# Layer 1's half-empty bank as one burst over all row groups, with later weight loads and a new order of steps

**Trace summary.** One profiled execution on the slowest core, in us unless ns is written; L12 is line 12 of the kernel. 1 busy time (PEld: TensorE's weight loads), 2 busy tenths in 40 slices (PEclk: granted clock), 3 DMA queues, 4 the chain that ended last, 5 costly groups with the idle time before them and its releaser, 6 DMA issues.

```text
span 1157.0 us, 16550 instructions
## 1 busy us (share of the span) xinstructions
PE 894.3 (77%) x7176; PEld 204.0 (18%) x7176; DVE 527.1 (46%) x495; ACT 280.3 (24%) x214; POOL 427.0 (37%) x452
## 2 busy tenths in 40 slices
PE   4222386758988977898669879848988798999998
PEld 1000031112221211121112112101211121122222
DVE  3100181436353933374136337323643374388882
ACT  3000182445443701343312334204000000000001
POOL 6777207253425055523732251453315505500000
PEclk8555595779777977698659879877988898699999
DMA  3510021020202020010201002110100101111010
GB/s 127 191 33 13 6 70 46 15 55 7 53 7 55 18 59 10 19 50 7 57 7 32 6 11 50 26 29 7 33 5 10 37 20 19 28 39 28 2 30 1
DMA packets 30089, 38.12 MB, mean 33 GB/s; under 512 B 11232, under 2 KB 19312, under 8 KB 29760
## 3 DMA queue, kind: packets, MB, share of 16 engines
q1 hardware_dynamic: 13968, 24.29, 7.2%
q0 software_dynamic: 14336, 7.37, 4.3%
q10 hardware_dynamic: 1712, 5.41, 1.2%
HBM read 21.22 MB, written 0.07 MB: 18 GB/s over the span
## 4 chain that ended last, share of the span: by engine, by line
PE 67%; another core or an unknown queue 16%; issue 11%; ACT 3%; DVE 1%; ACTq 0%; DMA 0%; DVEq 0%; SPq 0%
PE t_ps L811 27%; PE z_ps L835 19%; PE x_ps L854 10%; PE x_ps L775 6%; PE x_ps L867 2%; ACT one_hot L593 2%; ACT one_hot L596 1%; PE t_ps L854 1%; PE t_ps L775 1%; DVE prod L696 1%; PE t_ps L867 1%; ACT tables L569 0%; DMA prod<-idx_lay 0%; PE x_ps L879 0%
## 5 line engine op out<-in xcount | busy, mean ns | idle before, releaser
L696 DVE TENSOR_TENSOR prod<-t_ps,e_t 128x1024 f32<-128x1024 f32 x392 | 460.5, 1214 | 467.5 <-remote 263.0
L544 POOL DMA_INDIRECT rows<-cold_tables,idx x448 | 426.8, 953 | 579.4 <-DVE e_t L703 444.8
L811 PE MATMUL t_ps<-e_t,w_sb 32*64 32x512 f32 x3120 | 360.4, 658 | 60.0 <-issue 51.6
L835 PE MATMUL z_ps<-prod,select 128*32 128x512 f32 x1560 | 261.3, 647 | 53.5 <-issue 36.3
L593 ACT ACTIVATE one_hot<-hot_sb,row_number 128x2048 bf16<-128x2048 f16 (+1 forms) x61 | 116.7, 1913 | 253.1 <-remote 171.8
L854 PE MATMUL x_ps<-z_sb,w_sb 128*32 128x512 f32 x800 | 140.7, 640 | 13.6 <-issue 12.3
L811 PEld LDWEIGHTS t_ps<-e_t,w_sb 32*64 32x64 f32 x3120 | 75.1, 137 | 320.3 <-issue 225.2
L775 PE MATMUL t_ps<-one_hot,tables 128*32 128x512 bf16 x198 | 45.4, 542 | 97.8 <-issue 90.6
L775 PE MATMUL x_ps<-one_hot,tables 128*32 128x512 bf16 x1074 | 94.5, 409 | 26.2 <-issue 21.4
L596 ACT ACTIVATE one_hot<-one_hot 128x2048 bf16<-128x2048 bf16 (+1 forms) x61 | 111.4, 1827 | 1.9
L674 DVE TENSOR_SCALAR one_hot<-hot_sb,row_number 128x2048 bf16<-128x2048 f16 (+1 forms) x51 | 35.5, 718 | 128.9 <-remote 91.1
(11 more groups left out here) (29 smaller groups left out, 69.5 us busy)
## 6 DMA issues: line engine op xcount, KB each, us to landing
e_t<-e_t SPq DMA_DIRECT2D x64, 128.0 KB
rows<-cold_tables,idx POOLq DMA_INDIRECT x448
e_t<-e_t SPq DMA_DIRECT2D x112, 64.0 KB
hot_sb<-hot_ids SPq DMA_DIRECT2D x10, 512.0 KB
w_sb<-w_lay ACTq DMA_DIRECT2D x1, 1792.0 KB
z_sb<-hot_tables SPq DMA_DIRECT2D x4, 320.0 KB, 4.6
w_sb<-w_lay ACTq DMA_DIRECT2D x1, 1152.0 KB
w_sb<-w_lay ACTq DMA_DIRECT2D x1, 896.0 KB
```

The source lines that it names most:

```text
L544: pool.indirect_dma_start(out=rows[:, slot, span, :], out_offset=None, in_=table, in_offset=bass.IndirectOffsetOnAxis(ap=idx[:, n, span:sp ...
L696: nc.vector.tensor_tensor(prod[:, u % PROD_SLOTS, 0:banks, :], t_ps[:, at:at + banks, :], by, ALU.mult).then_inc(mult_done, 1)
L811: mm = nc.tensor.matmul(t_ps[cols, at + n, :], w_sb[part, b, cols], e_t[part, e_slot(k, of[side]), :], start=True, stop=True)
L835: mm = nc.tensor.matmul(z_ps[E * q:E * q + E, :], select[:, E - PER - PER * s:2 * E - PER - PER * s], prod[:, (u + q // 2) % PROD_SLOTS, q ...
```

**Timings so far.**

| | before |
|---|---|
| median of 3 runs | 1164.33 us (1160.81 to 1166.68) |
| profiled execution, its own time | 1158.74 us |
| its span | 1157.0 us |
| mean granted TensorE clock | 0.802 |
| PE, PEld, DVE, ACT, POOL busy | 77%, 18%, 46%, 24%, 37% |
| chain that ended last | PE 67%, unknown queue 16%, issue 11%, ACT 3% |

**Computes.**

```python
e = jnp.stack([tbl_0[ids[:, 0]], ..., tbl_39[ids[:, 39]]], axis=1)      # (2048, 40, 32)
vi, vj = e[:, _I_IDX, :], e[:, _J_IDX, :]                                # all pairs i < j
z = jnp.einsum('bke,kef,bkf->bk', vi, W, vj)                             # (2048, 780)
h = jnp.concatenate([z, dense_ctx], axis=1)                              # 780 + 16
h = jnp.maximum(h @ W_top1 + b_top1, 0.0)                                # 512
h = jnp.maximum(h @ W_top2 + b_top2, 0.0)                                # 256
y = h @ W_top3                                                           # 1
```

**Patch.** The 16 rows and the 16 dense rows of the small bank are laid into each of the four groups of 32 rows (rotated, by small copies within SBUF), W_top1's rows for it likewise, one tile of 128 outputs per row group. One burst of matmuls on 32 rows makes all four tiles' share into the banks of a pair burst; VectorE moves that share into h1, and adds the other six banks' sum to it before ScalarE's Relu, in every chunk. Ids are halved and stored after the first `i` step, the second `i` comes earlier, and the weights of later bursts and layers are loaded after the first lookups. `ORDER` is new.

```diff
+SMALL_LAYER = len(BURSTS) - 2
+BURSTS.insert(SMALL_LAYER, (-1, -1))
...
-DENSE_AT = PER * SMALL_SLOTS
+DENSE_AT = PER * PER
...
 ORDER = """
-ppipppopohoppoohhOppohoppihppohooOophoophohphhhpopopohhopphOphhooopppophhohhhphohohpghOpoohhpOrohphghhoothrOho
...
-rgrt1gr1g11gr1g3rgrg3rgr1gr1gr1grgrr11111r111111112222222233
+ppippopopiphhohppOhohopopophpoOpoopphophopohohpohhhohpOhphoohhohpophhhopphhopoopOhogpppoohohphghhOoohpOrohrhtoh
...
+rgr1g1rg1rg1rg11gr1gr3gr3grg1r1r1111112222222233
...
-                    sp.dma_start(z_sb[DENSE_AT:DENSE_AT + dense_rows, bank % Z_RING, :],
-                                 dense_v[k]).then_inc(dense_loaded, 16)
+                    for m in range(PER):
+                        at = E * m + DENSE_AT
+                        sp.dma_start(z_sb[at:at + dense_rows, slot, :], dense_v[k]).then_inc(dense_loaded, 16)
+                        for n in range(1, PER):
+                            source = E * ((m + n) % PER)
+                            sp.dma_start(z_sb[E * m + PER * n:E * m + PER * n + PER, slot, :],
+                                         z_sb[source:source + PER, slot, :]).then_inc(dense_loaded, 16)
...
-                    if h == HOT_RING - 1:
+                    if h == 0:
                         act.wait_ge(hot_ids_raw, 16)
                         nc.scalar.copy(ids_half[:, :], ids_raw[:, :]).then_inc(ids_halved, 1)
-                        for n in range(1, len(W_PIECES)):
-                            load_w(act, n)
-                        act.dma_start(w1_sb[:, :, :], w1_lay).then_inc(consts, 16)
...
+                    if h == HOT_RING - 1:
+                        load_w(act, 1)
...
                     nc.scalar.copy(e_t[:, e_slot(k, c), :], bank_of(use)).then_inc(x_taken, 1)
+
+                    if k == 0 and c + 2 < len(W_PIECES):
+                        load_w(act, c + 2)
+                    elif k == 0 and c == len(W_PIECES) - 2:
+                        act.dma_start(w1_sb[:, :, :], w1_lay).then_inc(consts, 16)
...
-                        into = bank_of(use)
-                        if k == chunks - 1:
-                            act.wait_ge(h1_joined, m + 1)
-                            into = h1_sb[:, m, :]
-                        nc.scalar.activation(h1_sb[:, m, :], into, ACT.Relu,
+                        act.wait_ge(h1_joined, k * M1 + m + 1)
+                        nc.scalar.activation(h1_sb[:, m, :], h1_sb[:, m, :], ACT.Relu,
                                              bias=b1_sb[:, m:m + 1]).then_inc(x_taken, 1)
...
+                elif kind == "gen" and step[2] == SMALL_LAYER:
+
+                    if k:
+                        dve.wait_ge(x_made, use_no["h2", k - 1, M2 - 1] + 1)
+                    else:
+                        dve.wait_ge(table_split, 2 * len(PIECES))
+                    for half in range(2):
+                        u = first_unit(k, SMALL_LAYER) + half
+                        dve.wait_ge(gen_done, u + 1)
+                        at = 2 * (u % T_SLOTS)
+                        share = h1_sb[:, 2 * half:2 * half + 2, :]
+                        if k == chunks - 1 and EARLY:
+                            dve.wait_ge(x_taken, use_no["h1 early", k, 2 * half + 1] + 1)
+                            nc.vector.tensor_tensor(share, t_ps[:, at:at + 2, :], share, ALU.add).then_inc(mult_done, 1)
+                        else:
+                            nc.vector.tensor_copy(share, t_ps[:, at:at + 2, :]).then_inc(mult_done, 1)
...
-                elif kind == "layer1" and k == chunks - 1 and step[3] == Z_BANKS - 1:
+                elif kind == "layer1" and step[3] == Z_BANKS - 1:
...
-                    nc.vector.tensor_tensor(h1_sb[:, m, :], t_ps[:, tail_banks["h1", k, m], :], h1_sb[:, m, :],
+                    nc.vector.tensor_tensor(h1_sb[:, m, :], bank_of(("h1", k, m)), h1_sb[:, m, :],
                                             ALU.add).then_inc(h1_joined, 1)
...
+                if b == SMALL_LAYER:
+                    pe.wait_ge(dense_loaded, 16 * PER * PER * (k + 1))
+                    if k == 0:
+                        pe.wait_ge(consts, CONSTS)
+                    for half in range(2):
+                        pe.wait_ge(mult_done, u + half - T_SLOTS + 1)
+                        at = 2 * ((u + half) % T_SLOTS)
+                        for n in range(2):
+                            part = slice(E * (2 * half + n), E * (2 * half + n) + E)
+                            for side in range(2):
+                                cols = slice(P // 2 * side, P // 2 * side + P // 2)
+                                mm = nc.tensor.matmul(t_ps[cols, at + n, :], w1_sb[part, SMALL, cols],
+                                                      z_sb[part, (k * Z_BANKS + SMALL) % Z_RING, :], start=True, stop=True)
+                        mm.then_inc(gen_done, 1)
+                    return
```

More of the change, by code:

```diff
@@ L51 @@
 PROD_SLOTS = 6
-BATCHES = len(BURSTS)
+BATCHES = len(BURSTS) - 1
 Z_SLOTS = E // PER
@@ L70 @@
 SUMMED = []
-REDUCED = [b for b in range(len(BURSTS)) if b not in SUMMED]
+REDUCED = [b for b in range(len(BURSTS)) if b not in SUMMED and b != SMALL_LAYER]
 JOINED = SMALL - 1
-DENSE_AT = PER * SMALL_SLOTS
+DENSE_AT = PER * PER
+assert SMALL_SLOTS == 1
+FULL_BANKS = [kb for kb in range(Z_BANKS) if kb != SMALL]
 TILES_OF = [
@@ L158 @@
 ORDER = """
-ppipppopohoppoohhOppohoppihppohooOophoophohphhhpopopohhopphOphhooopppophhohhhphohohpghOpoohhpOrohphghhoothrOho
[L160 to L165, removed]
-rgrt1gr1g11gr1g3rgrg3rgr1gr1gr1grgrr11111r111111112222222233
+ppippopopiphhohppOhohopopophpoOpoopphophopohohpohhhohpOhphoohhohpophhhopphhpoopOhogpppoohohphghhOoohpOrohrhtoh
+ogohhhhgrhOgrgrgrghgrOOOgrhOtgrhrogOrhoOghhhOgtrrgrhgrgOhroOgrhghOOhghorgOthrrgrhOgrghhOgrhgrgrgOrorghrgthOrOO
+grhOgrgrghhghrOgOhrghrOgrhOOtgrrgrgrOghrOghhgrroghrohOghrghrgOhrg1t1Og1rOgrt1g11grrt1gO1rg11g11rgrhgrhgrhOghOr
+tgOrrohghrghhgOhrgrrOOghOrg11gr1gO1rgr1O1grtOhghrhhoOgorrgOrhhghrgohrghrhg1rg1t1gr1gr11gr2gOr2gr2gr2g2rtg2OrgO
+t2rOgr2grrOghrghhgrgrghrgrOOhgrhgrhgOrghgrrtg11g1Orgr1grrg11grrOg1rgrt1Ogr1g1trg1O1grOrhghrOghhOgohrgrrghhgOrh
+ghOrgrhgr1tgr1gr1tgr1gr1g1rgrrg3r3gr1g1rg11gr11grt2gr2g2rgrrg2rg2trg2rg22g3rgrgrgr3gr1grrtg11grg1grrg11grrg1rg
+r1tg11g1rgr1grrg1rtg11g1rgr1g1rrgr1g1rgt11gr11gr2g2rgr2gr2grtr2g22grrgrgrgrg2grgr1tg1rgrrgr1g1rg1rg1rg1t1grrg1
+rgr1g1rg1rg1rg11gr1gr3gr3grg1r1r1111112222222233
 """
@@ L181, in steps_of @@
     lookups = [(k, h, n) for k in range(chunks) for h in range(HOT[k]) for n in range(blocks[h])]
-    layer1 = [("layer1", k, m, kb) for k in range(chunks - 1) for m in range(H1_TILES) for kb in range(Z_BANKS)]
+    layer1 = [("layer1", k, m, kb) for k in range(chunks - 1) for m in range(H1_TILES) for kb in FULL_BANKS]
     layer1 += [("layer1", chunks - 1, m, kb) for m in range(H1_TILES) for kb in range(EARLY)]
-    layer1 += [("layer1", chunks - 1, m, kb) for kb in range(EARLY, Z_BANKS) for m in range(H1_TILES)]
+    layer1 += [("layer1", chunks - 1, m, kb) for kb in FULL_BANKS[EARLY:] for m in range(H1_TILES)]
     kinds = {
@@ L407, in wait_for_products @@
                     engine.wait_ge(sum_done, summed_to(k, b, u % 2))
+                elif b == SMALL_LAYER:
+                    engine.wait_ge(red_done, reduced_to(k, b - 1))
                 else:
@@ L525, in _ @@
                 elif kind == "red" and ends_bank(step[2]) and z_place(step[2])[0] == SMALL:
-                    bank = k * Z_BANKS + SMALL
+                    slot = (k * Z_BANKS + SMALL) % Z_RING
                     wait_for_z(sp, k, SMALL)
-                    sp.dma_start(z_sb[DENSE_AT:DENSE_AT + dense_rows, bank % Z_RING, :],
-                                 dense_v[k]).then_inc(dense_loaded, 16)
+                    for m in range(PER):
[5 more added lines that the diff above has]
+                                         z_sb[source:source + PER, slot, :]).then_inc(dense_loaded, 16)
                 elif kind == "layer3" and step[2] == M2 - 1:
@@ L602, in _ @@
                     nc.scalar.copy(e_t[:, e_slot(k, c), :], bank_of(use)).then_inc(x_taken, 1)
+                    if k == 0 and c + 2 < len(W_PIECES):
+                        load_w(act, c + 2)
+                    elif k == 0 and c == len(W_PIECES) - 2:
+                        act.dma_start(w1_sb[:, :, :], w1_lay).then_inc(consts, 16)
+                        act.dma_start(b1_sb[:, :], b1).then_inc(consts, 16)
+                        act.dma_start(b2_sb[:, :], b2).then_inc(consts, 16)
+                        act.dma_start(w3_sb[:, :], w3).then_inc(consts, 16)
+                        act.dma_start(w2_sb[:, :, :], w2.rearrange("(m p) n -> p m n", p=P)).then_inc(consts, 16)
                 elif kind == "layer1" and ends:
@@ L721, in _ @@
                                             sums[:, :, :, :].rearrange("p n s q -> p (n s q)")).then_inc(z_turned, 1)
-                elif kind == "layer1" and k == chunks - 1 and step[3] == Z_BANKS - 1:
```

(18 more changed lines are left out.)

**Outcome.** The edit cost 0.65% of the run time.

| | before | after |
|---|---|---|
| median | 1164.95 us (23 runs) | 1172.78 us (23 runs) |
| ratio after/before | | 1.0065, 95% interval 1.0047 to 1.0084 |
| span of the profiled execution | 1157.0 us | 1170.5 us |
| DVE busy | 527.1 us | 539.6 us |
| matmul instructions | 7176 | 7112 |

The burst of the small bank does nearly what was forecast of it by itself. The second is its timeline near the end (start, length, engine, line). The new burst is L829. It takes 1.20 us from its start to the next reduction here, and 1.05 us in the other three chunks of the trace with few gathers (see the experiments). The closing layer-1 work is 48 matmuls where the earlier trace rows have 64. VectorE's pass over the share (L705) and a join (L757) stand there too.

A forecast was written before the change was run, and what follows sets the result against it. The prediction took TensorE to bound the kernel where layer 1 acts. It summed 1164.3 - 12.8 (layer-1 matmuls saved) + 2 (joins holding the single bank) = 1153.5 us, range 1138 to 1164.

The forecast's parts named there:

- the new places of the turns: In the new order, taken only as interleaving other work around the joins; no size of its own was given.
- the sum: Layer 1 on TensorE: four groups of eight matmuls per chunk replaced by one burst, 3 x 3.4 + 2.7 = 12.8 us saved.
- TensorE sets the pace where layer 1 acts: From 1000 us: TensorE busy 58.08 of 60 us, then all 40, while VectorE has 33.3 of those 40.
- The slow start: From 16 to 136 us: one matmul each 0.7 to 2.8 us during first gathers; earlier ids counted for nothing.
- What was charged for VectorE: Eight double-bank passes and twelve joins, 18 us of work; 2 us taken back for joins holding the single bank.
- The late weight loads and the small copies: They hold up one-hots and burst, with joins holding the single bank: over 11 us, then 1168 us; slower had 0.11.

The follow-up runs named there:

- few gathers: Either kernel with every item of gathered rows after the first six fetched by one gather in place of sixteen: 751.4 us before, 747.09 us changed.
- the repeat: The changed kernel as it is, measured once more: 1170.16 us against 1164.6 us for the kernel before, ratio 1.0044.

**Why the prediction was wrong.**

The forecast was 1153.5 us, 11 us faster; the change was 0.65% slower, 1172.78 against 1164.95 us.

**The main cause: the new places of the turns, with which TensorE gets less work done while rows are gathered, 125 us in place of 137.** VectorE's turns of gathered rows release the next gathers, and TensorE nearly stops while rows are gathered. On a chip where the kernel before takes 1148.14 us, moving only the turns to their new places made it 1.4% slower (1166.53 us); putting them back in the changed kernel brought that level with the kernel before (1149.16 us). What is seen of the mechanism is that the new order joins gathers into longer stretches. In 20 us of gathers TensorE gets 81 to 93 matmul instructions done, nearly all in the first 10 us; in 40 us of unbroken gathers it gets 88 done. The kernel before has two such double stretches after its start, the changed one four. The joins do not explain the whole: the changed kernel with the turns put back has three of them, one more than the kernel before, and still gets 140 us of work done during gathers.

**The step that failed: nothing was counted for the new places of the turns.** The prediction took the new order as other work put between the joins, and priced only matmuls, joins and loads. The places cost the kernel before 18 us when moved alone, more than the whole 12.8 us that the sum had as its gain.

**"TensorE sets the pace where layer 1 acts" was read from the wrong place.** The stretch from 1000 to 1100 us, where TensorE is 97 to 100% busy, is where the gathers have just ended. In most of the span TensorE's time is what the gathers leave over: with 330 of 448 gathers taken away the kernel before took 751.4 us in place of 1148.14.

**The slow start was seen and set aside.** The prediction noted that TensorE issues one matmul per 0.7 to 2.8 us while GpSimd gathers (its row for the first 4.8 us has 12 matmuls, one each 0.4 us; its row further on one each 2.8 us), and called it a matter of the start. It holds in the whole kernel: in the last 20 us of a 40 us stretch TensorE issues 9 matmuls. So the places of the turns decide how often TensorE gets its first good 5 to 10 us within a stretch.

**The size of the saving.** The sum was 12.8 us at the granted clock, 10.7 us at the full one, less 2 us. With few gathers, at full clock, it measured 4.3 us (751.4 against 747.09), and in the traces only 2.3 us of that lie behind the first bank of z, where matmuls were removed. The burst and the removed matmuls have about the lengths forecast (1.05 us for three of the four bursts and 1.19 for the last, where 1.04 was forecast; 48 closing matmuls in 5.68 us where 64 took 7.46). But four groups fewer per chunk leave bursts with only a reduction of 0.93 us behind them, and such a burst can be paced by VectorE's two multiplications, 2.3 us, so that TensorE's freed time is not all used: eight such bursts between 300 and 705 us lose 2.2 us, and TensorE's matmuls wait 1.9 us for the small copies.

**What was charged for VectorE was wrong in kind.** The prediction took back 2 us for its added passes and joins, 18 us of work (17.7 us in the trace). Cut from 512 columns to 8 in the changed kernel with few gathers, they changed nothing: 553.1 us from the first bank of z to the end either way. With all gathers in place this was not tried.

**The late weight loads and the small copies** were what the prediction named as the strongest way to a slower kernel. The changed kernel with the turns put back keeps both and is level with the kernel before. The first turn comes at 169.81 us after and 169.56 before, and for the small copies TensorE's matmuls wait 0.9 us and its weight loads 2.2 us, which is paid out of the saving. So this rival named the side that came true, and not its cause.

**Left open.** Moving the turns cost the kernel before 18 us and moving them back gave the changed kernel 5 to 7 us, by ratios to the kernel before from separate sets of runs. Why single stretches hold more work with the old turns (6.9 us against 6.3 in the changed kernel) was not tried. And with old turns the changed kernel should show its 2 to 4 us, a ratio of 0.998 to 0.996; the interval, 0.997 to 1.0039, holds the smaller saving and no saving alike. Other letters of the order moved too, and were not tried alone. Of the 10.7 us of removed matmuls, 2.3 us show with few gathers, and some 4 us of the missing 8.4 have no cause shown.

**What to carry to other kernels.**

Before pricing work on an engine, check whether that engine runs at all beside the others: split its rate by whether each other engine is active. Where, as here, gathers and matmuls nearly exclude each other, the places of the instructions that release gathers matter more than some tens of removed matmuls, and joining two gathers' stretches can lose a whole stretch's share of TensorE work (here some 6.5 us). And removing filler between steps gains only down to the pace of the next engine, here VectorE's 2.3 us per burst.

**What the runs showed of the hardware.**

A run of indirect DMAs from GpSimd, one each 1.25 us, slows TensorE step by step to one matmul per 2.8 us, and the profile shows nothing that it waits for. Below is its timeline in the opening gathers of the kernel before; `issue` in the brackets stands for idle time in which the engine waited for nothing that the profile shows:

```profile
69.25 0.59 PE L775 MATMUL t_ps<-one_hot,tables 128*32 128x512 bf16 x1 [2.21 <-issue]
72.05 0.59 PE L775 MATMUL t_ps<-one_hot,tables 128*32 128x512 bf16 x1 [2.21 <-issue]
```

After the last gather it takes about 5 to 12 us to recover: after a single stretch of the kernel before TensorE was at 52 matmuls in 4 us from 5 us on, and after the 40 us stretch shown at 675 us it took 12 us. Gathers of 128 rows do it at 13 GB/s of traffic, and the pace is the same in a window that moves 186 GB/s (the first fence below), so bandwidth is not what runs out. What inside the chip does it, no run here tells.

It is not the clock. In the opening stretch of gathers the same window holds 12 matmuls in both kernels, at a granted clock of 0.50 (1.2 GHz) before and of 1.00 (2.4 GHz) after (span, then PE, PEld, DVE, ACT, POOL, clock, DMA share and GB/s; the first fence is the kernel before).

```profile
43.00:76.00 33.00, 7.03 (x12) 1.10 (x11) 2.33 (x3) 0.96 (x2) 25.07 (x27) 0.50 0.53 186
```

```profile
43.00:76.00 33.00, 7.00 (x12) 1.20 (x12) 1.49 (x2) 0.00 (x0) 25.00 (x27) 1.00 0.09 13
```

The whole time says the same. Of 25 executions of the changed kernel four had a mean granted clock of 0.84 and took 1171.3 to 1174.6 us; the other 21 had 0.78 to 0.80 and took 1165.4 to 1182.4 us, with the same mean of 1173 us. The profiled one of the four had the opening gathers at 1.00, and the profile of the repeat, at 0.79 over its span, has them at 0.50.

The two rows have 2750 ns from one matmul to the next, at either clock. The Trainium skill, "TensorE: Matmul & The Clock Gate", section "Back-to-back issue gap", gives columns/1.2 ns from one matmul to the next at the slower clock, which makes an estimate of 427 ns for 512 columns. The rows have 6.4 times that; the measurement decides, and the slower clock alone would not make this pace.
